# Sparse graph attention: dots of the next job ahead of the last job's tail, value chunks loaded by GpSimd

**Profile.** One profiled execution on the slowest core, in us unless ns is written; L12 is line 12 of the kernel. 1 busy time (PEld: TensorE's weight loads), 2 busy tenths in 40 slices (PEclk: granted clock), 3 DMA queues, 4 the chain that ended last, 5 costly groups with the idle time before them and its releaser, 6 DMA issues. The chain is left out here.

```text
span 674.8 us, 6209 instructions
## 1 busy us (share of the span) xinstructions
PE 501.2 (74%) x1472; PEld 248.8 (37%) x1472; DVE 446.1 (66%) x1530; ACT 394.3 (58%) x580; POOL 323.8 (48%) x354
## 2 busy tenths in 40 slices
PE   1999390558687798985978889768889987277971
PEld 0464140224333344442434444333444443034430
DVE  5567675366828878779287787782874667866640
ACT  4668867888367798883676988846324331222310
POOL 1000042773631657777405667783257778853110
PEclk9979886767989998988898889897999987688997
DMA  9996978998854388999643799864315883842100
GB/s 341 398 407 239 384 264 303 388 407 282 321 188 146 139 324 320 409 364 357 222 137 139 283 362 410 335 221 142 107 35 159 273 315 85 277 155 82 57 32 17
DMA packets 48359, 165.77 MB, mean 246 GB/s; under 512 B 16742, under 2 KB 17254, under 8 KB 44224
## 3 DMA queue, kind: packets, MB, share of 16 engines
q0 software_dynamic: 32640, 85.10, 36.2%
q1 hardware_dynamic: 15680, 80.24, 30.7%
HBM read 185.10 MB, written 8.67 MB: 287 GB/s over the span
## 5 line engine op out<-in xcount | busy, mean ns | idle before, releaser
L525 POOL DMA_INDIRECT ring<-in_kv,sorted_record x184 | 194.3, 1056 | 84.4 <-issue 52.9
L954 PE MATMUL bank<-w_scores,hT 128*128 128x512 f32 x256 | 141.6, 705 | 15.0 <-ACT hT L627 14.9
L599 ACT ACTIVATE words<-mask,one_bias 128x4096 uint8<-128x4096 f32 x32 | 118.7, 3709 | 25.2 <-DMA mask<-in_adj 25.2
L988 PE MATMUL bank<-ring,diag 128*128 128x512 f32 x198 | 98.7, 639 | 30.2 <-ACT diag L653 30.1
L975 PE MATMUL bank<-w_out,ctxT 128*128 128x512 f32 x256 | 117.7, 603 | 1.2 <-ACT ctxT L632 1.2
L756 DVE CUSTOM_DVE_ANT_0 product<-ring,q_t 128x512 f32<-128x512 f32 x184 | 116.1, 691 | 0.9
L606 ACT ACTIVATE sign_junk<-mask 128x4096 uint8<-128x4096 uint32 x32 | 115.2, 3600 | 0.0
L954 PEld LDWEIGHTS bank<-w_scores,hT 128*128 128x128 f32 x256 | 56.3, 232 | 79.5 <-issue 61.1
L561 POOL DMA_INDIRECT records<-record,place x32 | 33.9, 1059 | 106.7 <-DVE place L732 98.1
L684 DVE MAX8 cand<-words 128x8 uint32<-128x256 uint32 x128 | 44.8, 412 | 43.3 <-ACT words L599 43.3
L988 PEld LDWEIGHTS bank<-ring,diag 128*128 128x128 f32 x198 | 39.6, 205 | 81.1 <-issue 74.9
(11 more groups left out here) (121 smaller groups left out, 611.4 us busy)
## 6 DMA issues: line engine op xcount, KB each, us to landing
mask<-in_adj SPq DMA_DIRECT2D x32, 2048.0 KB, 9.6
ring<-in_kv SPq DMA_DIRECT2D x8, 1024.0 KB, 16.2
ring<-in_kv,sorted_record POOLq DMA_INDIRECT x184, 7.1
ring<-in_wq SPq DMA_DIRECT2D x1, 1024.0 KB, 8.7
ring<-in_wk SPq DMA_DIRECT2D x1, 1024.0 KB, 10.8
ring<-in_wv SPq DMA_DIRECT2D x1, 1024.0 KB, 15.9
ring<-in_wmT SPq DMA_DIRECT2D x1, 1024.0 KB, 18.1
records<-record,place POOLq DMA_INDIRECT x32
```

The source lines that it names most:

```text
L525: nc.gpsimd.indirect_dma_start(out=ring[:, position, :], out_offset=None, in_=kv, in_offset=bass.IndirectOffsetOnAxis(ap=sorted_record[:, ...
L599: nc.scalar.activation(words[t % 2][:, :].bitcast(U8), mask[t % 2][:, :], ACT.Relu, scale=EXACT, bias=one_bias[:, :], accum_out=ones_sum[: ...
L954: nc.tensor.matmul(p_proj[j % 2][:, :], hT[:, c, :], w_scores[:, c, :], start=(c == 0), stop=(c == C - 1))
L988: nc.tensor.matmul(p_ctx[:, :], diag[:, n % DIAGS, :], ring[:, job.at(s), D:2 * D], start=(s == 0 and not job.last), stop=(s == job.weighe ...
```

**Timings so far.**

- median of 3 runs: 679.03 us (678.21 to 681.98)
- profiled execution, its own time: 676.57 us
- its span in the trace: 674.8 us
- PE busy: 501.2 us, 74% of the span
- DVE busy: 446.1 us, 66%
- ACT busy: 394.3 us, 58%
- POOL busy: 323.8 us, 48%
- DMA: 165.77 MB, mean 246 GB/s

**Computes.**

```python
# N = 4096 rows, D = 512; adj is 0/1 with about 4 ones in a row
h = relu(layernorm(x))
q = h @ Wq.T + bq; k = key @ Wk.T + bk; v = value @ Wv.T + bv
scores = (q @ k.T) / sqrt(N) * adj
scores = where(abs(scores) < 1e-5, -1e9, scores)
out = x + (softmax(scores) @ v) @ Wm.T + bm
```

**Patch.** The diff reorders the loop on four engines. VectorE does q, dots and mask of job j before the output of job j-2 and the tail of job j-1. TensorE does the projection of job j+1 first, then the turn of context j-1, the shift sums (split from the projection as `sum_shift`), the output product, and the turn of h(j+2). ScalarE does h(j+2) and the exponentials before the count of tile j+12 and the copy of context j-1, and packs the next mask last. GpSimd stores job j-3 instead of j-2 and before the gather of x. GpSimd, not SyncE, issues the 8 value chunks (each behind a packed mask tile) and the loads of sorted records; SyncE's mask loads run without them. The x ring grows from 6 to 7 tiles, and five small buffers share space with others.

```diff
-X_RING = 6
+X_RING = 7
 # SyncE: load_values and load_sorted leave; order in front
-            for name, src in (("wv", wv), ("wmT", wmT)):
-                sp.dma_start(raw[name], ...).then_inc(late_weights_in, 16)
-            load_mask(2); load_values(0); load_values(1); load_mask(3); load_values(2); load_values(3)
-            for t in range(4, 8): load_mask(t)
-            for i in range(4, J): load_values(i)
-            for t in range(8, T): load_mask(t)  # and load_sorted in between
+            sp.dma_start(raw["wv"], ...); load_mask(2); sp.dma_start(raw["wmT"], ...)
+            for t in range(3, T): load_mask(t)
 # GpSimd
+            def load_values(i):
+                pool.wait_ge(words_made, i + 1)
+                if i >= 4:
+                    pool.wait_ge(values_summed, i - 3)
+                nc.gpsimd.dma_start(value_chunk[i % 4], ...).then_inc(values_in[i], 16)
+            def load_sorted(g):
+                pool.wait_ge(recorded, 16 * GROUP * (g + 1))
+                nc.gpsimd.dma_start(sorted_record[:, ...], ...).then_inc(sorted_in, 16)
+            for i in range(J):
+                load_values(i)
             scatter_records(0)
+            load_sorted(0)
...
             for j in range(T):
                 make_rstd(j + 1)
+                store_out(j - 3)
                 gather_x(j + 3)
-                store_out(j - 2)
                 scatter_records(g)  # at rank_step_of(g)
                 gather(j + 2)
+                load_sorted(g)      # at rank_step_of(g)
 # ScalarE
             for j in range(T):
                 turn_h(j + 1)
+                make_h(j + 2, j + AHEAD)
+                exponentials(j)
+                count_nonzero(j + AHEAD)
                 turn_ctx(j - 1)
+                diagonals(j)
                 make_words(j + AHEAD + 1)
-                exponentials(j)
-                diagonals(j)
-                count_nonzero(j + AHEAD + 1)
-                make_h(j + 2, j + AHEAD + 2)
 # VectorE
             for j in range(T):
-                read_out(j - 2)
-                add_tail(j - 1)
                 read_q(j)
                 score_slots(j)
                 mask_scores(j)
+                read_totals(g)      # at rank_step_of(g)
+                read_out(j - 2)
+                add_tail(j - 1)
                 search(j + AHEAD)
                 make_weights(j)
+                make_place(g)       # at rank_step_of(g); was ahead of search
                 decode(j + AHEAD)
 # TensorE
             turn_h(0)
             multiply_h(0)
+            sum_shift(0)
+            turn_h(1)
             for j in range(T):
-                turn_h(j + 1)
-                turn_ctx(j - 1)
                 multiply_h(j + 1)
+                turn_ctx(j - 1)
+                sum_shift(j + 1)
                 multiply_ctx(j - 1)
+                turn_h(j + 2)
                 weigh(j)
```

More of the change, by code:

```diff
@@ L149, in graph_attention @@
         one_hot = sb("one_hot", [P, P])
-        totals = sb("totals", [P, P])
-        ranked = sb("ranked", [P, CELLS])
+        totals = product[1][:, 0:P]
+        ranked = key_of[:, 0:CELLS]
         rank = sb("rank", [P, GROUP])
@@ L170, in graph_attention @@
         w0 = sb("w0", [P, 1])
-        odd_found = sb("odd_found", [P, T])
-        odd_sum = sb("odd_sum", [P, T])
-        odd_max = sb("odd_max", [P, T])
+        odd_found, odd_sum, odd_max = (edge_key[:, i * T:(i + 1) * T] for i in range(3))
         BAD = GROUP + 2
@@ L440, in load_mask @@
                 sp.dma_start(mask[t % 2][:, :], adj[bass.ts(t, P), :]).then_inc(mask_in[t % 2], 16)
[L442 to L451, removed]
             load_mask(0)
@@ L458, in _ @@
             load_mask(1)
-            for name, src in (("wv", wv), ("wmT", wmT)):
-                sp.dma_start(raw[name], src.rearrange("(k p) n -> p k n", p=P)).then_inc(late_weights_in, 16)
+            sp.dma_start(raw["wv"], wv.rearrange("(k p) n -> p k n", p=P)).then_inc(late_weights_in, 16)
+            load_mask(2)
+            sp.dma_start(raw["wmT"], wmT.rearrange("(k p) n -> p k n", p=P)).then_inc(late_weights_in, 16)
             sp.dma_start(bm_wide[:, :], bm.partition_broadcast(P)).then_inc(late_weights_in, 16)
[L462 to L468, removed]
-                load_mask(t)
[L470 to L476, removed]
+            for t in range(3, T):
+                load_mask(t)
             for b in range(X_RING):
@@ L569, in make_rstd @@
                     nc.gpsimd.tensor_tensor(rstd[:, j:j + 1], var_eps[:, j:j + 1], half[:, :], ALU.pow).then_inc(rstd_made, 1)
+            def load_values(i):
+                pool.wait_ge(words_made, i + 1)
+                if i >= 4:
+                    pool.wait_ge(values_summed, i - 3)
+                nc.gpsimd.dma_start(value_chunk[i % 4], kv[i * W:(i + 1) * W, D:2 * D].rearrange("(k p) n -> p k n", p=P)
+                                    ).then_inc(values_in[i], 16)
+            def load_sorted(g):
+                pool.wait_ge(recorded, 16 * GROUP * (g + 1))
+                nc.gpsimd.dma_start(sorted_record[:, g * GROUP:(g + 1) * GROUP, :],
+                                    records[g * ROWS:(g + 1) * ROWS, :].rearrange("(i p) k -> p i k", p=P)).then_inc(sorted_in, 16)
+            for i in range(J):
+                load_values(i)
             scatter_records(0)
+            load_sorted(0)
             for j in range(3):
@@ L584, in _ @@
                 gather(j + 2)
+                for g in range(1, GROUPS):
+                    if j == rank_step_of(g):
+                        load_sorted(g)
+            store_out(T - 3)
             store_out(T - 2)
@@ L661, in _ @@
             turn_h(0)
+            make_words(AHEAD - 1)
             make_h(1, AHEAD - 1)
-            for t in range(AHEAD - 1, AHEAD + 1):
-                make_words(t)
-                count_nonzero(t)
+            count_nonzero(AHEAD - 1)
+            make_words(AHEAD)
             for j in range(T):
                 turn_h(j + 1)
+                make_h(j + 2, j + AHEAD)
+                exponentials(j)
+                count_nonzero(j + AHEAD)
                 turn_ctx(j - 1)
+                diagonals(j)
                 make_words(j + AHEAD + 1)
-                exponentials(j)
-                diagonals(j)
-                count_nonzero(j + AHEAD + 1)
-                make_h(j + 2, j + AHEAD + 2)
             turn_ctx(T - 1)
@@ L722, in read_totals @@
                 dve.wait_ge(rank_summed, 2 * g + 1)
-                nc.vector.tensor_copy(totals[:, :], p_rank[:, 0:P]).then_inc(totals_made, 1)
+                nc.vector.tensor_copy(totals, p_rank[:, 0:P]).then_inc(totals_made, 1)
             def make_place(g):
                 dve.wait_ge(rank_summed, 2 * g + 2)
-                nc.vector.tensor_tensor(ranked[:, :], p_rank[:, P:P + CELLS], one_hot[:, 0:CELLS], ALU.mult).then_inc(rank_step, 1)
+                nc.vector.tensor_tensor(ranked, p_rank[:, P:P + CELLS], one_hot[:, 0:CELLS], ALU.mult).then_inc(rank_step, 1)
                 dve.wait_ge(rank_step, 2 * g + 1)
-                nc.vector.reduce_sum(rank[:, :], ranked[:, :].rearrange("p (c t) -> p t c", c=CLASSES), AX.X).then_inc(rank_step, 1)
+                nc.vector.reduce_sum(rank[:, :], ranked.rearrange("p (c t) -> p t c", c=CLASSES), AX.X).then_inc(rank_step, 1)
                 dve.wait_ge(rank_step, 2 * g + 2)
@@ L864, in judge_scans @@
                 dve.wait_ge(found_made, T)
-                nc.vector.tensor_tensor(odd_found[:, :], found[:, :], nonzero[:, :], ALU.not_equal).then_inc(verdict_step, 1)
-                nc.vector.scalar_tensor_tensor(odd_sum[:, :], nonzero[:, :], ONE, ones_sum[:, :],
+                nc.vector.tensor_tensor(odd_found, found[:, :], nonzero[:, :], ALU.not_equal).then_inc(verdict_step, 1)
+                nc.vector.scalar_tensor_tensor(odd_sum, nonzero[:, :], ONE, ones_sum[:, :],
                                                ALU.mult, ALU.not_equal).then_inc(verdict_step, 1)
                 dve.wait_ge(verdict_step, 2)
-                nc.vector.reduce_sum(verdict[:, 0:1], odd_found[:, :], AX.X).then_inc(verdict_step, 1)
-                nc.vector.reduce_sum(verdict[:, 1:2], odd_sum[:, :], AX.X).then_inc(verdict_step, 1)
+                nc.vector.reduce_sum(verdict[:, 0:1], odd_found, AX.X).then_inc(verdict_step, 1)
+                nc.vector.reduce_sum(verdict[:, 1:2], odd_sum, AX.X).then_inc(verdict_step, 1)
                 dve.wait_ge(used_made, GROUPS)
@@ L878, in judge @@
                 dve.wait_ge(max_made, T)
-                nc.vector.tensor_scalar(odd_max[:, :], neg_max[:, :], -MASKED / 2, 0.0, ALU.is_gt, ALU.add,
+                nc.vector.tensor_scalar(odd_max, neg_max[:, :], -MASKED / 2, 0.0, ALU.is_gt, ALU.add,
                                         accum_out=verdict[:, GROUP + 1:GROUP + 2]).then_inc(verdict_step, 1)
@@ L906, in _ @@
             for j in range(T):
-                read_out(j - 2)
-                add_tail(j - 1)
+                read_q(j)
```

(14 more changed lines are left out.)

**After the run.** New time over old: 0.9539, so faster.

The changed kernel takes 647.29 us (median of 4 runs, 645.25 to 649.48) against 678.62 us for the kernel before beside it. The ratio is 0.9539 with a 95% interval of 0.948 to 0.9599: faster by 31.3 us. The profiled execution took 645.25 us, its span in the trace is 643.5 us.

The account below looks back on a forecast made before the run. The prediction took the serial exchange of VectorE and TensorE to bound the loop, and TensorE's idle time of about 117 us to bound the gain. Half back, 58 us, less about 4 us for new waits, gave 625 us, range 590 to 662.

Parts of the forecast that it names:

- 54: Whole kernel: the gain in us forecast from 58 us of idle time coming back, less about 4 us for new waits.
- A serial exchange of VectorE and TensorE bounds the loop: Loop of 32 jobs: VectorE and TensorE wait on each other; VectorE waits 65.4 us for weighing, 59.4 for output product.
- The row of 16 matmuls in 7.03 us: Job with 16 slots: 16 matmuls end at 336.54 us; VectorE, idle for 13.23 us, starts the tail at 336.58.
- No work is removed; what is freed is idle time: Behind the first 120 us: work stays, and TensorE's idle time, about 117 of 542 us, bounds the gain.
- Half of the idle time comes back, 58 us, less 4 us for new waits, 625 us: Loop: an estimated half of TensorE's idle time, 58 us, returns, about 4 us of it lost, giving 625 us.
- New waits cost about 4 us: Loop: of the 58 us of idle time coming back, about 4 us are lost to new waits.
- shared DMA engines and ring slots: Loop: reasons against full gain: gathers share DMA engines with masks, ring slots of the tail come free later; not sized singly.
- The front stays as it was: First 120 us: nearly unchanged, DMA engines 0.91 and 0.86 busy; who issues the value chunks changes no byte.
- Late rows hold back the older tail, 714 us: Half of the jobs: dots stalled on gathered rows delay the tail, some 2.2 us each, 35 us more; slower had chance 0.09.

**Why the kernel is 31 us faster, and why not 54.**

The main cause is the order of the loop: VectorE forms the dots of a job while TensorE still works on the job ahead. The kernel before with only the loads changed took 677.7 us (ratio 0.9996), the changed order with the loads left on SyncE took 651.9 us (0.9614); so the order, with the seventh x tile and the later stores that belong to it, brings 26 of the 31 us. With VectorE's order alone put back the kernel took 788.0 us: ScalarE's copy of the context, now behind the mask count, and the output product that waits for it lengthen the chain of a job (19.93 us in the one shown), and this pays only together with VectorE's order.

Point by point:

- **A serial exchange of VectorE and TensorE bounds the loop.** Right in part. VectorE's waits for the weighing and for the output product fell from 124.8 to 57.1 us, and the time fell by 31.3 us. But it fell in the first jobs, around three 16-slot jobs and at the end. In the three stretches of six jobs behind the first three 16-slot pairs, 18 of the 32 jobs, these waits fell too, from 47.1 to 19.5 us, and the time rose from 253.5 to 256.8 us: other waits took their place. The row of 16 matmuls in 7.03 us, read as the weighing of a 16-slot job, is only its end: the whole is 28 matmuls in 15.07 us, and VectorE's wait of 13.23 us lies inside it.
- **No work is removed; what is freed is idle time.** Nearly. TensorE's idle time from 120 us to the last store fell from 117 to 94.5 us, 23 us. Its busy time fell too, by 9.3 us: the 198 matmuls of the weighing took 90.4 us instead of 98.7, at 593 instead of 639 ns each, while its two large products together took 2.6 us more.
- **Half of the idle time comes back, 58 us, less 4 us for new waits, 625 us.** This is the step that missed; the range of 590 to 662 us holds the measured 647.3. The term was more than twice too large, since it took one share for all stages. Around three of the four 16-slot jobs TensorE became full (39.33 us busy of 41.60 in one pair, 95%), and these pairs gained 3.6, 5.75 and 5.5 us. In the fourth pair VectorE is the fullest (83%), and it gained 0.6. In the 18 jobs behind the first three pairs TensorE was idle for 40.0 us before and 41.3 after: nothing came back. There the sorted records, x rows and rstd of a new group come late. ScalarE's waits for x grew from 5.4 to 58.8 us in all, 30.3 of them at the first jobs of the three new groups. q's waits for rstd grew from 1.6 to 28.1 us: 15.9 in the jobs in which GpSimd scatters a group's records, 12.2 at jobs 26 and 27. With the x rows of the first job of three groups gathered by the numbers of the group ahead, so that these jobs compute on other rows, 9.6 us of the waits for x went and the kernel took 639.0 us, 8.3 us less.
- **New waits cost about 4 us.** Too small: earlier x rows alone gave 8.3 us; the rest of the new waits was not priced alone. Moving only the normalization of the new groups' first jobs later, out of the way of the exponentials, took most of ScalarE's wait off there and left the time at 644.5 us, within the uncertainty. So the wait is not ScalarE's order alone. Which step behind the late rows counts most, rstd or the gathers, stays open. The change itself moved the places of the records to the end of a step on VectorE: the scatters of the third group start 12.8 us into a step of 13.8 us, before 10.2 us into one of 17.6. This move was not run alone.
- **GpSimd's issues as a limit.** The prediction named only shared DMA engines and ring slots. That GpSimd's single queue sets the pace was tried by giving the output stores to SyncE, which leaves out the permutation of the rows: 657.1 us, slower, since the stores landed late behind masks and GpSimd waited 51.0 us for them. So the run does not settle it for the whole loop. Jobs 4 to 8 took the same 13.1 to 16.2 us each, so the count of issues does not show as their limit; what the trace shows there are waits inside the queue (15.90 us for the places, 6.39 for the sorted records). From q of job 22 to q of job 26 the time fell from 52.9 to 49.0 us: there GpSimd issues gathers without a pause, and its queue is on the path.
- **The front stays as it was.** Nearly, and its time did not count by itself. q of job 0 came 6.6 us earlier, with DMA engines busy at 0.97 and 0.90 instead of 0.91 and 0.86, but the loads alone changed nothing at the end; what they add to the new order (651.9 to 647.3 us) is not told apart. The Trainium skill, "DMA: Bandwidth & Descriptors", section "Issuing engines are not separate DMA queues", says that transfers run on the same 16 DMA engines whoever starts them. This case agrees in so far as the kernel moved 165.77 MB before and after, and the ratio with the loads alone was 0.9996.
- **Late rows hold back the older tail, 714 us.** It did not come. The waits of dots for gathered rows are 8.3 us in all.

The Trainium skill, "Perfetto Trace Analysis", section "Optimization Strategy", says that the most contended engine may change from one stretch of a kernel to the next, and that interleaving such stretches can help. The trace agrees with the first: TensorE is the fullest at 95% of one 16-slot pair, ScalarE by a little in the six jobs behind it (70.17 of 87.88 us), VectorE in the last pair (34.87 of 41.77 us). No run here shows the second.

**What to carry to other kernels.**

Before taking a share of the idle time as the gain, go stage by stage. The heaviest stage, overlapped, cannot be shorter than its fullest engine's work, here 39 us for a pair that took 47; and 18 of the 32 jobs gained nothing, though their waits for the exchange fell by 27.6 us. Follow the inputs of the next step too; when the main wait goes, the late one behind it (rows by freshly sorted numbers, in one queue with scatters) becomes the next. A new order on several engines is one change: here the parts on the other engines, without VectorE's, made the kernel 110 us slower than before.

**What the runs showed of the hardware.**

Of TensorE's two large products the one that followed its idle time was the slower. Before, the projection came first and took 705 ns a matmul, the output product 603; after, the output product waits for the context and takes 709, the projection 611. These are rows of the kernel before and, in the second fence, of the changed kernel (busy us, mean ns, idle before):

```profile
L954 PE MATMUL bank<-w_scores,hT 128*128 128x512 f32 x256 | 141.6, 705 | 15.0 <-ACT hT L627 14.9
...
L975 PE MATMUL bank<-w_out,ctxT 128*128 128x512 f32 x256 | 117.7, 603 | 1.2 <-ACT ctxT L632 1.2
```

```profile
L973 PE MATMUL bank<-w_out,ctxT 128*128 128x512 f32 x256 | 142.5, 709 | 28.2 <-ACT ctxT L626 28.1
...
L949 PE MATMUL bank<-w_scores,hT 128*128 128x512 f32 x256 | 119.4, 611 | 10.6 <-ACT hT L621 10.6
```

One case of it, TensorE in the changed kernel behind 17.11 us of idle time. Its granted clock is 0.50, the lower of its two levels of 1.2 and 2.4 GHz, from 555.02 to 558.00 us, in the first product, and 1.00, the upper, from 562.44 to 566.10, in the next:

```profile
552.55 1.11 PE L964 MATMUL bank<-ident,ctx_t 128*128 128x128 f32 x4 [17.11 <-DVE ctx_t L809]
...
555.02 6.07 PE L973 MATMUL bank<-w_out,ctxT 128*128 128x512 f32 x8
...
562.44 3.68 PE L949 MATMUL bank<-w_scores,hT 128*128 128x512 f32 x8
```

The 8 matmuls of the first product took 6.07 us, the 8 of the next 3.68 us. So the slow stretch behind idle time moved from one product to the other and was not removed (the two together took 259.3 us before and 261.9 after, though the weighing took 8.3 us less): the mean granted clock from 120 us to the end was 0.89 before and 0.88 after.
